# A weighted one-hot in a graph layer: 18 compare-and-scale operations per tile in place of two wide two-input operations

**Profile.** The page is one execution under the profiler, slowest core; times in us unless marked ns, Lnnn a source line. Parts: engine busy times, 40 slices in busy tenths (PEclk is TensorE's granted clock), DMA queues, the critical chain, the costliest instruction groups (busy, mean ns, idle before and its releaser), DMA issues. The chain is left out here.

```text
span 3511.7 us, 51296 instructions
## 1 busy us (share of the span) xinstructions
PE 3107.1 (88%) x14393; PEld 2547.9 (73%) x14393; DVE 2015.8 (57%) x5898; ACT 1059.1 (30%) x2171; POOL 2074.2 (59%) x2093
## 2 busy tenths in 40 slices
PE   1788459999999999999999966899999999999998
PEld 0344238788888888888888865777877877787787
DVE  2677546565655656565565334556556656566664
ACT  0455203333333333333333320232222222232222
POOL 0222466565665656566565033778777777878770
PEclk7899779999999999999999966999999999999999
DMA  4222433333333333333333032434434334344340
GB/s 147 65 70 70 119 93 110 101 109 103 106 114 98 109 98 113 103 107 111 96 111 96 15 117 66 113 102 112 108 106 112 107 107 114 106 108 112 102 112 12
DMA packets 221503, 349.69 MB, mean 100 GB/s; under 512 B 61646, under 2 KB 163480, under 8 KB 221461
## 3 DMA queue, kind: packets, MB, share of 16 engines
q0 software_dynamic: 86400, 236.97, 24.3%
q1 hardware_dynamic: 135061, 112.22, 10.9%
HBM read 297.80 MB, written 51.25 MB: 99 GB/s over the span
## 5 line engine op out<-in xcount | busy, mean ns | idle before, releaser
L1550 POOL DMA_INDIRECT ring<-htab,idx x900 | 1025.9, 1140 | 266.9 <-issue 263.3
L728 POOL DMA_INDIRECT ring<-xtab,idx x900 | 938.2, 1042 | 270.4 <-issue 270.4
L1257 ACT ACTIVATE h<-ps,bn 128x250 f32<-128x250 f32 x800 | 401.0, 555 | 931.3 <-PE ps L1062 746.5
L1903 PE MATMUL ps<-ring,kT_all 128*125 128x257 f32 x1800 | 432.7, 402 | 31.0 <-DVE kT_all L2091 31.0
L1966 PE MATMUL ps<-W,h 128*125 128x256 f32 x1600 | 393.8, 393 | 48.3 <-ACT h L2034 48.2
L1903 PEld LDWEIGHTS ps<-ring,kT_all 128*125 128x125 f32 x1800 | 356.9, 200 | 102.8 <-DVE kT_all L2091 41.1
L1062 PE MATMUL ps<-h,W 128*128 128x250 f32 x1600 | 372.6, 375 | 18.3 <-ACT h L1257 18.3
L1190 PE MATMUL ps<-Wo,h 128*125 128x256 f32 x1600 | 380.4, 381 | 3.7 <-ACT h L1257 1.2
L1062 PE MATMUL ps<-uT,W 128*128 128x250 f32 x1600 | 379.1, 379 | 1.8 <-ACT h L1257 1.8
L1966 PEld LDWEIGHTS ps<-W,h 128*125 128x125 f32 x1600 | 304.2, 194 | 102.0 <-ACT h L2034 57.3
L1947 PE MATMUL ps<-uT,W 128*128 128x250 f32 x1600 | 369.3, 376 | 0.0
(11 more groups left out here) (320 smaller groups left out, 3492.0 us busy)
## 6 DMA issues: line engine op xcount, KB each, us to landing
ring<-xtab,idx POOLq DMA_INDIRECT x900
ring<-htab,idx POOLq DMA_INDIRECT x900, 2.8
htab<-hrow SPq DMA_DIRECT2D x25, 252.0 KB
nslow_d<-zeros SPq DMA_DIRECT2D x25, 250.0 KB
xin<-in_x SPq DMA_DIRECT2D x50, 125.0 KB
xtab<-ring SPq DMA_DIRECT2D x50, 125.0 KB
xnT_d<-xT SPq DMA_DIRECT2D x50, 125.0 KB, 3.6
base<-nslow_d SPq DMA_DIRECT2D x25, 250.0 KB
```

The source lines that it names most:

```text
L728: pool.indirect_dma_start(ring16[:, u, c, 0:2 * D], None, xtab, bass.IndirectOffsetOnAxis(ap=idx[:, u, c:c + 1], axis=0)).then_inc(b_rows[ ...
L1257: act.activation(target[:, m, :], ps[bank][:, m * D:m * D + TP], ACT.Relu, bias=bn[:, layer, 1, 2 * e + m:2 * e + m + 1], scale=bn[:, laye ...
L1550: pool.indirect_dma_start(ring[:, u, c, :], None, htab, bass.IndirectOffsetOnAxis(ap=idx[:, u, c:c + 1], axis=0)).then_inc(c_rows[u], 16)
L1903: last = pe.matmul(ps[u][0:T, 0:D + 1], big[:, u, c, :], ring[:, u, c, 0:D + 1], start=(c == 0), stop=(c == CH - 1))
```

**Timings so far.**

| | us |
|---|---|
| time, median of 3 runs (lowest, highest) | 3515.95 (3513.97, 3516.26) |
| the profiled execution's own time; its span | 3513.85; 3511.7 |
| TensorE matmul busy in the span | 3107.1 (88%) |
| VectorE busy | 2015.8 (57%) |
| GpSimd busy | 2074.2 (59%) |
| steady part of the last stage, 2192 to 3432 us: TensorE, VectorE, GpSimd busy | 1147.80, 748.53, 981.17 of 1240 |
| granted TensorE clock in that part | 0.96 of full speed |
| the 900 gathers of the last stage (L1550): shortest, median, longest, mean of one | 0.942, 0.946, 3.037, 1.140 |
| two successive products for the first tile of a pair (L2091) start at | 2767.13, 2819.29 |

**Computes.**

```python
xn = _layernorm(x, axis=-1)
# graph part: softmax over the edges of a node (tgt), weighted sum of gathered rows
h_src = h[src]
ex = jnp.exp(scores - mx[tgt])
se = jax.ops.segment_sum(ex, tgt, num_segments=N)
attn_weights = ex / (se[tgt] + 1e-10)
agg = jax.ops.segment_sum(h_src * attn_weights[:, None], tgt, num_segments=N)
h_combined = h + agg                       # then tanh onto a ball
...
x = x + L1_gnn(xn, ...) + L1_mix(xn, ...)
# experts: two best of eight per token
for e in range(E):
    h = jax.nn.gelu(tokens @ w1[e] + b1[e], approximate=False)
    y = h @ w2[e] + b2[e]
    out = out + combine[:, e:e + 1] * y
```

**Change tried.**

`one_hot` made all 18 x 125 comparisons of a tile in one operation with two tensor inputs, both broadcast views. `edge_weights` multiplied the result by the broadcast weights in a second one. After the change a small copy (`places`) brings the tile's 18 places per partition to a fixed buffer, and `edge_weights` runs 18 operations on 128x125 elements each. Every one reads `iota`, compares it with the place and multiplies by the weight, both given as one value per partition, and writes the float32 result straight to `big`.

```diff
+        relc = lay[:, 0:2 * CH].rearrange("p (u c) -> p u c", u=2)
...
-                def one_hot(i, u):
+                def places(i, u):
                     t = i * 2 + u
                     wait(dve, c_P, t - 1)
-                    dve.tensor_tensor(hot[:, u, :, :], col(relw[:, bass.ds(t * CH, CH)], T),
-                                      mid(iota[:, :], CH), ALU.is_equal).then_inc(c_hot, 1)
+                    dve.tensor_copy(relc[:, u, :], relw[:, bass.ds(t * CH, CH)]).then_inc(c_hot, 1)

                 def edge_weights(i, u):
                     t = i * 2 + u
                     wait(dve, c_hot, t + 1)
                     wait(dve, c_E, t + 1)
                     wait(dve, c_agg, t - 1)
-                    dve.tensor_tensor(big[:, u, :, :], hot[:, u, :, :], col(hk[:, u, :], T), ALU.mult).then_inc(c_P, 1)
+                    for c in range(CH):
+                        last = dve.tensor_scalar(big[:, u, c, :], iota[:, :], relc[:, u, c:c + 1], hk[:, u, c:c + 1],
+                                                 ALU.is_equal, ALU.mult)
+                    last.then_inc(c_P, 1)
```

More of the change, by code:

```diff
@@ L2218, in body @@
                     if ahead:
-                        one_hot(j + 2, 0)
+                        places(j + 2, 0)
                     if front:
@@ L2234, in body @@
                     if ahead:
-                        one_hot(j + 2, 1)
+                        places(j + 2, 1)
                     add_expert(j, 4)
@@ L2245, in body @@
                     add_expert(j, 7)
-                one_hot(0, 0)
+                places(0, 0)
                 edge_weights(0, 0)
-                one_hot(0, 1)
+                places(0, 1)
                 edge_weights(0, 1)
-                one_hot(1, 0)
+                places(1, 0)
                 for stage in (combine, ball_norm, ball_scale, x3):
@@ L2254, in _ @@
                 edge_weights(1, 0)
-                one_hot(1, 1)
+                places(1, 1)
                 router(0)
```

**Effect.** The kernel needs nearly the same time, 0.32% more.

The changed kernel takes 3526.94 us, the median of 7 runs (3523.71 to 3532.91); before it is 3515.95 us in 7 runs beside them. The ratio is 1.0032, 95% interval 1.002 to 1.0043: slower by 0.3%, where 3475 us was forecast.

The account below looks back on a forecast made before the run. GpSimd's gathers and TensorE were taken to share the last stage's bound, TensorE alone afterwards. Gelu wait -47 us and second-tile weights +12 us gave -35 us, with the prologue -41 us: 3475 us, range 3430 to 3515 us.

Parts of the forecast that it names:

- the gathers are held up by the wide two-input operations: Last stage, GpSimd: each wide operation costs the gather queue about 1.4 to 1.9 us, some 6.6 us per pair.
- freeing them gives TensorE back 47 us: Last stage: with earlier gathers TensorE regains its 47.2 us wait behind ScalarE's late gelu.
- 18 operations at an estimated 0.165 us, 3.0 us in all: VectorE, a tile's weights: 18 small operations take 3.0 us against 2.5 us for the wide product.
- 26.1 + 12 = 38.1 us: TensorE's wait for second tiles' weights: existing 26.1 us, plus 12 us added over 24 pairs.
- each added 0.5 us of wait: Second tile's product on TensorE's path: 0.5 us longer wait per pair, 12 us in 24 pairs.
- the forecast's own sum: Whole kernel: -47 us gelu wait, +12 us second-tile weights, then some microseconds from the prologue, giving -41 us.
- 6 us for the prologue: Prologue, where wide operations also stand in the chain: some microseconds more gained, taking -35 us to -41 us.
- the 52.2 us given for a pair: Last stage: a pair takes 52.2 us before the change, with GpSimd issuing without a real pause.
- the route to a slower kernel: Operations not overlapping, near 0.245 us each: product 4.4 us, gathers held up as before, about 3560 us; slower given 0.14.

**Why the prediction was wrong.**

The forecast was 3475 us, faster by 41 us; the measured time is 3526.94 us, slower by 11 us.

**The main cause.** The 18 small operations take 4.7 us per tile where the wide product took 2.50 us, and for the second tile of each pair TensorE has nothing else to do meanwhile. Its wait for these weights grew from 26.1 to 75.8 us in the steady part of the last stage (2192 to 3432 us), which uses up the 47.2 us that the freed gathers gave back. Behind the longer idle time the granted clock fell to 0.52 in the pair looked at closely, and the second tile's sums grew from 9.22 us on average to 10.52 us. With 7 unneeded matmuls in that gap the clock stayed at 1.00 and the kernel took 3467.38 us, 60 us less than the changed kernel, with more work. With the wide operations put back for the second tile alone it took 3456.72 us; put back for the first tile alone, 3525.84 us, no better than the full change.

**Right: the gathers are held up by the wide two-input operations, and freeing them gives TensorE back 47 us.** The forecast said that a gather under a wide operation takes 2.3 to 2.8 us instead of 0.95, and that TensorE would get back the 47.2 us for which it waited behind a late gelu. Before, the 186 gathers of the pairs that overlapped a wide operation took 1.87 us on average, the other 678 took 0.95 us. After, the mean gather fell from 1140 to 964 ns, and that wait went to nothing. The link between the two is ScalarE: it waits for a tile's gathers, makes the edge weights, and only then runs the gelu for which TensorE waits. Its wait for gathers from 2192 to 3432 us (total, times, longest), then one such case in the timeline, all of the kernel before:

```profile
ACT L1995 <- DMA ring<-htab,idx: 127.0, 22, 7.8
```

```profile
2709.37 1.28 ACT L1995 ACT_TABLE_LOAD   x1 [6.57 <-DMA ring<-htab,idx]
...
2712.40 1.55 ACT L2034 ACTIVATE h<-ps,cols 128x250 f32<-128x250 f32 x4
...
2713.28 3.49 PE L1966 MATMUL ps<-W,h 128*125 128x256 f32 x8 [2.78 <-ACT h L2034]
```

The 127.0 us are gone in the changed kernel. With the wide operations left for the second tile alone they are 27.4 us, and the wait behind the gelu is 4.0 us.

The Trainium skill's page "SBUF — State Buffer", section "Who interferes with whom", says that a VectorE instruction with two SBUF inputs contends with a GpSimd instruction that reads SBUF; this trace agrees (2.82 us against 0.95). The same section lets a `tensor_scalar` in a two-port mode contend too; here the gathers within the 18 operations took 1.05 us at most, so if they ran in such a mode, it cost the gathers nothing to be seen.

**The step that failed: 18 operations at an estimated 0.165 us, 3.0 us in all.** The estimate rests on one row of 900 columns (747 ns), which in proportion would give 0.104 us for 125 columns; the forecast allowed 0.165 us and does not show how it came to that. Measured is 0.255 us from start to start, 4.7 us in all. What it missed is the price of two values per partition (the place and the weight), which each of the 18 operations pays: with constants in their place the operations took 2.80 to 3.02 us per 18, 0.152 to 0.165 us from start to start, which is the estimate (in part by luck: where no gather ran beside them they took 2.50 us). TensorE then waited 37.7 us for the second tile's weights, where the forecast had 26.1 + 12 = 38.1 us, and the kernel took 3463.18 us. The trace of before had a hint of it:

```profile
L1614 DVE TENSOR_SCALAR relw<-relw,gx 128x900 f32<-128x900 f32 x1 | 0.7, 747 | 0.0
L785 DVE TENSOR_SCALAR kT_all<-relw 128x900 f32<-128x900 f32 x1 | 0.6, 628 | 0.0
```

The first reads two scalars from `gx`, one value per partition each, and does two steps per element; the second has one constant and does one step. So the 119 ns between them mix two differences; the 122 ns between 340 and 218 ns, where only the scalars changed, do not. The Trainium skill's page "VectorE: DVE Perf Modes", section "The TRN2 errata — SBUF-src ops pay a fixed extra latency per instruction", says that many small tiles pay a fixed cost each where one large one pays it once; the trace agrees, since with two values per partition 900 columns in one operation took 747 ns, 0.83 ns each, and 125 columns took 340 ns, 2.72 ns each.

**The second omission: the price of idle time was taken as the idle time.** The forecast charged each added 0.5 us of wait as 0.5 us. Counted over the same work, from the first to the last of the 24 sums of a second tile behind 2192 us, the kernel before took 1225.75 us and the changed one 1237.66 us, 11.9 us more. TensorE's waits in it hardly changed in sum: before, 47.21 us behind the gelu, 26.93 for the product and 10.35 for the experts' shares (`wT`), together 84.5 us; after, 76.66 for the 18 operations and again 10.35, together 87.0 us. What changed is where they lie, and TensorE was busy 9.4 us longer with the same work: 421.6 us in place of 391.4 with the graph sums, 630.6 in place of 651.4 with the expert matmuls. Before, nine of the 21 waits behind the gelu were followed by expert matmuls of 3.4 to 3.8 us where 1.99 is usual. After, the waits for the second tile's weights are 3.3 us long on average, and the sums behind them are 1.3 us longer than before. With the measured wait the forecast's own sum would have been -47 + 50 - 6 = -3 us; the clock's 9.4 us were in no term of it. The Trainium skill's page "TensorE: Matmul & The Clock Gate", section "HAM oscillation — how this bites in real kernels", has idle gaps between matmuls drop the clock, as these rows show; it did so behind 3.3 us of idle time and, in 16 of 24 pairs of the kernel before, behind 0.3 to 1.4 us and a gap of 0.45 us just ahead (sums of 9.46 us and more). In the other 8 pairs the sums took 8.08 us behind waits of 1.1 to 1.2 us; what makes the difference is open.

**Two smaller terms.** The forecast added 6 us for the prologue, where the wide operations stand in the chain too. They did not come: from the first edge weights of the stage to the first of the sums above it took 73.75 us before and 73.68 us after. And the 52.2 us given for a pair are one pair's; 23 pairs took 53.3 us on average.

**Wrong in the other direction:** the route to a slower kernel was given as 1.9 us more per pair and as much delay of the gathers as before, 3560 us. The product's 4.4 us in it was close to the measured 4.7, and the added wait came; the delay of the gathers did not.

**Not settled:** whether the 122 ns are the reading of the two values or a slower way of running, and at what rate the small operations read their columns. An even count changed nothing (126 columns, 3524.9 us), and 172 columns gave 0.4 ns per added column in the operation's own time but 1.1 ns from start to start.

**What to carry to other kernels.**

Cutting a wide operation into many small ones can free another engine and still lose, if the burst stands on the bounding engine's path: price it by start-to-start time with the same kinds of operands (constants or values per partition), and place the relief only where the burst is hidden, as with the first tile here (3456.72 us). Where TensorE bounds, look at the clock behind each of its waits: nearly the same idle time in other places (87.0 against 84.5 us) went with 9.4 us more for the same matmuls, and filling the gap with unneeded matmuls gave 60 us.

**What was not expected of the hardware.**

- Two values per partition in place of two constants add 122 ns to a `tensor_scalar` of 128x125 (340 against 218 ns).
- With constants, such operations and the gathers hold each other up: most bursts of 18 took 2.80 us and more in place of 2.50, and in four pairs a gather took 2.31 us in place of 0.95. With values per partition neither is seen (4.7 us with or without gathers, gathers of 1.05 us at most).
- Adding 7 matmuls to every steady pair made the kernel 60 us shorter; the granted clock went from 0.94 to 1.00.
- Sums that read the same amount of data took from 7.98 to 11.12 us, by the clock granted behind the wait in front of them; with the gap filled all of the steady ones took 7.98 to 8.09 us.
